# Clamped table lookups spread over copies of the last row

## The edit

The table gets 127 copies of each of the 28 tables' last row behind that row. The upper bound of the clamp, a constant in SBUF that was the same for all partitions, becomes the last row plus the partition's number, so that a clamped index on partition p reads the p-th row from the last. The values read are the same. All of it is data that the host prepares; the program on the core has the same instructions, and its `table` grows from 57,500 to 61,056 rows.

```diff
+COPIES = P - 1
...
-    size = np.array([VOCAB] * N_CAT + [N_ROWS] * 2, f4)
-    base = np.array([VOCAB * j for j in range(N_CAT)] + [N_CAT * VOCAB, N_CAT * VOCAB + N_ROWS], f4)
-    idx_cst = np.ascontiguousarray(np.broadcast_to(np.stack([size, size - 1, base]), (P, 3, NF)))
-    table = np.concatenate([v["cat_tables"].reshape(-1, EMB), v["user_emb"], v["item_emb"]])
+    tables = [v["cat_tables"][j] for j in range(N_CAT)] + [v["user_emb"], v["item_emb"]]
+    size = np.array([len(rows) for rows in tables], f4)
+    base = np.array([sum(len(rows) + COPIES for rows in tables[:j]) for j in range(NF)], f4)
+    top = size - 1 + np.arange(P, dtype=f4)[:, None]
+    idx_cst = np.stack([np.broadcast_to(size, (P, NF)), top, np.broadcast_to(base, (P, NF))], axis=1)
+    table = np.concatenate([part for rows in tables for part in (rows, np.repeat(rows[-1:], COPIES, axis=0))])
```

## The program it belongs to

```python
u, it = user_emb[user_input], item_emb[item_input]          # 12500 rows of 64 each
num_vec = numeric_feats[:, :, None] * num_W + num_b         # 13 x 64
cat_vec = 26 lookups, cat_tables[j][categorical_feats[:, j]] # 1250 rows of 64 each
x0 = concatenate([u, it, num_vec, cat_vec])                 # 41 * 64 = 2624 columns
x = x0
for i in range(4): x = x0 * (x @ Wc[i] + bc[i]) + x         # Wc[i] is 2624 x 2624
h = relu(x0 @ W0 + b0)                                      # W0 is 2624 x 1024
for i in range(3): h = relu(h @ Wh[i] + bh[i])              # Wh[i] is 1024 x 1024
return sigmoid(concatenate([x, h]) @ Wf + bf)
```

## The kernel as it stood

| | |
|---|---|
| median of 3 runs | 419.89 us (lowest 419.18) |
| span of the profiled execution, slowest core (3) | 418.4 us (the cores: 413.1 to 418.4) |
| busy share: PE, DVE, ACT, POOL | 92%, 79%, 65%, 12% |
| DMA: weight queue q1, gather queue q0, share of 16 engines' span | 94.9%, 1.4% |
| moved | 135.46 MB, mean 324 GB/s |
| chain that ended last | PE 45%, DMA 38%, DVE 9%, ACT 6% |

### One profiled run, no edit

How to read it: one execution, slowest core, us unless ns; L and a number is a source line. 1 busy time by engine, 2 the same in 40 slices (tenths; PEclk the granted TensorE clock), 3 DMA queues, 4 the chain that set the end, 5 groups by cost and what they waited for, 6 DMA issues and landing times.

```text
span 418.4 us, 4549 instructions; the slowest of 8 cores (413.1 to 418.4 us)
## 1 busy us (share of the span) xinstructions
PE 383.2 (92%) x1806; PEld 320.8 (77%) x1806; DVE 330.6 (79%) x241; ACT 273.7 (65%) x227; POOL 50.5 (12%) x37
## 2 busy tenths in 40 slices
PE   0887689999999999999998999999999998899997
PEld 0565377978878998998886998988986766688776
DVE  1568767778687986878988797788869888899795
ACT  3566457565565875768866675866858776766673
POOL 3888820000000000001110000200000000000000
PEclk9989679999999999999999999999999999999999
DMA  7999999999999999999999999999999999999980
GB/s 228 326 322 310 263 344 344 338 345 340 338 348 345 344 333 334 344 342 336 336 341 348 346 334 339 336 338 348 320 320 345 339 352 332 339 339 348 322 289 16
DMA packets 17855, 135.46 MB, mean 324 GB/s; under 512 B 2357, under 2 KB 2758, under 8 KB 5158
## 3 DMA queue, kind: packets, MB, share of 16 engines
q1 hardware_dynamic: 16910, 134.19, 94.9%
q0 software_dynamic: 896, 0.92, 1.4%
q10 hardware_dynamic: 28, 0.05, 0.0%
HBM read 135.03 MB, written 0.13 MB: 323 GB/s over the span
## 4 chain that ended last, share of the span: by engine, by line
PE 45%; DMA 38%; DVE 9%; ACT 6%; issue 1%; SPq 0%; ACTq 0%; DVEq 0%
PE ps L642 43%; DMA raw<-stream 38%; DVE w_lo L563 7%; ACT w_hi L449 6%; PE ps L593 1%; DVE x L491 1%; PE ps L600 1%; DVE xT_hi L480 1%; ACT wfh L396 0%; PE ps L764 0%; ACT f_blocks L380 0%; PE ps L697 0%; PE ps L614 0%; ACT x0T_hi L402 0%; DVE x L508 0%
## 5 line engine op out<-in xcount | busy, mean ns | idle before, releaser
L563 DVE TENSOR_TENSOR w_lo<-raw,w_hi 128x2624 fp32r<-128x2624 f32 (+9 forms) x150 | 291.0, 1973 | 75.8 <-ACT w_hi L449 75.6
L449 ACT CAST w_hi<-raw 128x2624 fp32r<-128x2624 f32 (+9 forms) x150 | 242.3, 1645 | 102.1 <-DMA raw<-stream 98.4
L642 PE MATMUL ps<-w_hi,xT_hi 128*128 128x438 f32 (+3 forms) x252 | 59.3, 369 | 1.7 <-ACT w_hi L449 1.7
L642 PE MATMUL ps<-w_lo,xT_hi 128*128 128x438 f32 (+3 forms) x252 | 58.3, 364 | 1.0 <-DVE w_lo L563 0.9
L642 PE MATMUL ps<-w_hi,x0T_hi 128*128 128x512 f32 (+4 forms) x194 | 57.7, 375 | 1.0 <-ACT w_hi L449 0.9
L642 PE MATMUL ps<-w_hi,xT_lo 128*128 128x438 f32 (+3 forms) x252 | 57.4, 361 | 0.0
L642 PE MATMUL ps<-w_hi,x0T_lo 128*128 128x512 f32 (+4 forms) x194 | 56.3, 367 | 0.0
L642 PE MATMUL ps<-w_lo,x0T_hi 128*128 128x512 f32 (+4 forms) x194 | 51.2, 376 | 2.9 <-DVE w_lo L563 2.8
L642 PEld LDWEIGHTS ps<-w_lo,xT_hi 128*128 128x128 f32 (+1 forms) x252 | 45.8, 188 | 5.8 <-DVE w_lo L563 3.2
L642 PEld LDWEIGHTS ps<-w_hi,xT_hi 128*128 128x128 f32 (+1 forms) x252 | 45.0, 189 | 6.5 <-issue 4.0
L642 PEld LDWEIGHTS ps<-w_hi,xT_lo 128*128 128x128 f32 (+1 forms) x252 | 46.4, 188 | 2.7
(11 more groups left out here) (73 smaller groups left out, 182.6 us busy)
## 6 DMA issues: line engine op xcount, KB each, us to landing
raw<-stream SPq DMA_DIRECT2D x60, 1312.0 KB, 17.9
raw<-stream SPq DMA_DIRECT2D x29, 1024.0 KB, 16.4
raw<-stream SPq DMA_DIRECT2D x6, 1313.0 KB, 18.7
raw<-stream SPq DMA_DIRECT2D x4, 1280.0 KB
raw<-stream SPq DMA_DIRECT2D x4, 512.0 KB, 15.2
raw<-stream SPq DMA_DIRECT2D x3, 656.0 KB
raw<-stream SPq DMA_DIRECT2D x2, 867.0 KB, 12.8
raw<-stream SPq DMA_DIRECT2D x2, 704.0 KB
```

The costliest lines, as they stand in the source:

```text
L449: nc.scalar.copy(slot(w_hi, i, a, b), slot(raw, i, a, b)).then_inc(s_hi, 1)
L563: nc.vector.tensor_tensor(slot(w_lo, i, a, b), slot(raw, i, a, b), slot(w_hi, i, a, b), ALU.subtract).then_inc(s_lo, 1)
L642: return nc.tensor.matmul(ps[:, ph.bank0 + c, 0:n], st[where, pos, :], moving[where, a:a + n], start=start, stop=stop, skip_group_check=ph ...
```

## A guess before measuring

It took the core as bound by its DMA queues in the first 60 us; 419.9 us less 0.5 to 1 us gave about 419.1 us, range 416.3 to 420.9 us.

## Measured

The kernel needs nearly the same time, 0.41% less.

The changed kernel took 417.67 us (median of 14 runs) against 419.19 us for the kernel before (14 runs); the ratio is 0.9959, with a 95% interval of 0.9946 to 0.9972. By this ratio the change brought 1.7 us (1.2 to 2.3 us); the two medians, over all runs, differ by 1.5 us. In the profiled executions the slowest core went from 418.4 us (core 3) to 415.9 us (core 6); core 3 itself now takes 413.3 us. A few disturbed executions are left out of all ratios.

A forecast was written before the change was run, and what follows sets the result against it.

The forecast's parts named there:

- the 419.9 us that the forecast started from: Whole kernel: time taken for the kernel before, from which the forecast subtracted 0.5 to 1 us.
- The place: First 60 us: DMA queues bound the core, busy from 4 us on; a byte moved badly there delays weights to the end.
- No engine waited for a gather: Gathers: waits for them pay nothing; the last of the first group is issued at 17.1 us and transposed at 36.2 us.
- The size: Whole kernel: the change wins 0.5 to 1 us of 419.9 us.
- the spread of the excess: First 62 us: the gathers' 2.9 us excess spread evenly over 28 gathers leaves 0.5 us for the five.
- the 2.9 us: First 62 us: gathers hold the engines 5.6 us against 2.7 us at stream rate; 2.9 us is the most winnable.
- The dip: 48 to 52 us: 140 and 233 GB/s cost 1.8 us, perhaps through the bias transfers; little of it counted.
- the 10 to 12 us: Window with user, item and column 1 under way: 281 GB/s moved, a loss of 0.35 us against 339.
- The way to slower: Five gathers: the repeated row was the cheap case; new addresses double their 1.0 us share, to 420.9 us; no separate chance given.

## Afterwards

### Why the prediction was right on the whole, and where it was wrong

The forecast was 419.1 us, 0.5 to 1 us less than before, in a range of 416.3 to 420.9 us; measured was 417.67 us, ratio 0.9959 (0.9946 to 0.9972), 1.7 us less. The range also held no gain at all, and the 419.9 us that the forecast started from is 0.7 us above the later median of the same kernel, so it is partly luck that the measured time lies inside; the steps tell more.

**Main cause.** Five of the 28 gathers (user, item and the categorical columns 1, 9 and 18) had by the input ranges about 112 of 128 descriptors that read one 256-byte row. While such a gather is under way, DMA packets of the core take longer, the gather's own or others, and the core's full DMA engines bring fewer weights. Shown by sending all 28 gathers to the last row of their tables: with one row for each the kernel took 429.39 us (ratio to the kernel before 1.0143), with 128 neighbouring copies 421.37 us (0.9956), the gathers' queue holding 18.7% and 6.5% of the engines in the first 62 us. That is about 0.29 us for a repeated gather, and 1.4 us for five, an estimate that takes all gathers as alike. With the enlarged table, but the clamped indices on one row again, the ratio was 0.9989 (0.996 to 1.0018) and there were slow packets again (column 1 at 528 to 1,207 ns on four cores), so the layout alone does not make the gain.

**The place was right.** The start is bound by the DMA engines, and what they lose there is lost at the end: 0.6 to 0.8 MB more by 62 us on the four cores that lagged before (1.7 to 2.4 us at 340 GB/s), among them the slowest, and 1.7 us off the time. No engine waited for a gather before or after, as forecast.

**The size was too small.** The step that failed is the spread of the excess: the forecast took the 2.9 us by which the gathers' packets on the slowest core exceeded the stream's rate, spread them evenly over 28 gathers, and gave 0.5 us to the five. The excess of an ordinary gather is not that of a repeated one. In the changed kernel the gathers still hold 6.1 to 6.9% of the engines, about 4 us for 0.92 MB that take 2.7 us at the stream's rate, so some 1.3 us of excess is there for the 28 gathers without any repeated row. On the four cores that lagged, the gathers held 7.7 to 9.2% before, in the mean 1.3 us more than in the changed kernel, and that part belonged to the five. Their lag was worth 1.7 to 2.4 us, so the weights' own packets were slowed too: on the slowest core those started from 50 to 52 us took 67 ns for each KiB, against 48 ns from 200 to 300 us. The forecast did not have this term: its 2.9 us counted the gathers' packets alone and was no upper bound. The Trainium skill, DMA: Bandwidth & Descriptors, section "Why small descriptors are slow (HBM only)", gives a fixed cost for every packet, worked out there as 27% for a 256-byte descriptor, which consecutive descriptors joined into one packet share. The trace has these rows in packets of 2,048 bytes, eight rows each, so the 27% does not carry over to them as it stands; what the 1.3 us consists of is open.

**The dip was read as the wrong thing.** The slowest core moved 140 and 233 GB/s from 48 to 52 us, worth 1.8 us, and the forecast gave little of it to the change, since it came several us after the issue of column 18 and could belong to the bias transfers. But a gather's packets start several us after its issue: on this core column 18 was issued at 43.6 us, and its packets started from 48.2 to 49.5 us, in the dip, at 1.1 us each. For the same reason only user's packets, from 11.2 us on, fell into the 10 to 12 us in which the forecast saw user, item and column 1 under way. In the changed kernel the dip is gone on all four cores that had it, with the bias transfers unchanged. A look at all eight cores would have shown four of eight with it.

**The way to slower did not come.** Rows at new addresses cost no more than the repeated one: with all 28 gathers on neighbouring rows the ratio, 0.9956, is that of the change.

**What stays open.** How the gain is divided among user, item and columns 1, 9 and 18. With columns 1 and 18 alone made distinct the ratio was 0.9994 (0.9979 to 1.0009), with the other three alone 0.9968 (0.9948 to 0.9988); equal shares fit both intervals, and so does a larger share of user and item, which are issued back to back at the head of the gathers. Why a repeated row is slow in the memory was not measured.

### What to carry to other kernels

When clamped, padded or default indices send most descriptors of a gather to one row, give them copies to read, one for each partition: here it cost 0.9 MB of table and no instruction. The DMA engines were full here, and no kernel with room on them was tried; about 0.3 us for each gather of 128 rows (0.16 to 0.41 us) is what this kernel showed. Look at the moved bytes of all cores in the stretch before blaming a dip on something else, and at single packets, since an average over all gathers hides a few long packets. If no gather's packets are long, look at the stream's own: they can carry the delay.

### What the hardware showed that was not expected

In several executions a slow gather hit one core of each neighbouring pair (0 and 1, 2 and 3, 4 and 5, 6 and 7) and spared the other, though both read the same repeated row number from copies of their own. Column 18 was slow in the kernel before on cores 1, 3, 4 and 6 (1,119 to 1,346 ns a packet, and 84 to 180 ns on the other four). With column 18 alone distinct, column 1 was slow on cores 1, 3, 4 and 7 (664 to 1,518 ns, 84 to 148 ns on the others). With every gather on one row, column 1 was slow on cores 1, 2, 5 and 6 (2,251 to 2,366 ns, 84 to 216 ns on the others). With columns 1 and 18 alone distinct no gather was slow, and still one core of each pair (1, 3, 5 and 7) had moved 0.39 to 0.65 MB less than its neighbour by 62 us. It is not always so: with distinct rows for all columns but 1 and 18, column 18 was slow on cores 3 and 7 alone. The Trainium skill, HBM Reference, section "Specifications (TRN2)", says that the two cores of a pair share one memory and its bandwidth; the pattern agrees with a contest inside the pair, but no run here kept one core of a pair idle, so this is not shown.

The delay also reaches packets that don't read the repeated row. With columns 1 and 18 alone distinct, the stream of core 3 lost 30% of its rate for 4 us (230 and 238 GB/s, against 337 GB/s on this core from 200 to 300 us) while no gather's packets took over 302 ns in the mean. On core 3 of the kernel before, the packets that by their order belong to column 17, whose indices lie inside the table, took 633 ns, with column 18 started 1.4 us behind; some of these may be column 18's own.
